# A Mamba-2 and mixture-of-experts layer on eight cores: two z slices in the LayerNorm stage, routing beside the rest of z, output weights as a bf16 copy in DRAM

### Which function is being tuned?

```python
xn = _layernorm(x, axis=-1)
x = x + attn(xn) + ffn(xn)

# attn: I = 4096, N = 128, HEADS = 64, P = 64, K = 4
zxbcdt = xn @ in_proj_w.T
z, xBC, dt = jnp.split(zxbcdt, [I, I + (I + 2 * N)], axis=-1)
xBC = silu(causal depthwise conv over 4 tokens of xBC + conv_b)
x, B, C = jnp.split(xBC, [I, I + N], axis=-1)
dt = jnp.clip(jax.nn.softplus(dt + dt_bias), 0, 100)
y = state-space scan of x, B, C, dt * A  + x * D
y = y * rsqrt(mean(y * y) + EPS) * silu(z) * norm_w
attn = y @ out_proj_w.T

# ffn: 8 experts of 1024 hidden columns, the best 2 for each token
logits = jnp.tanh(xn @ Wg1.T) @ Wg2.T
scores = softmax of the two largest logits, 0 elsewhere
h = silu(einsum('td,ehd->teh', xn, Wup) + bup)
ffn = einsum('te,teo->to', scores, einsum('teh,eoh->teo', h, Wdown) + bdown)
```

### What does the change do?

The LayerNorm stage (`phaseP`, in place of `phase0`) works with three buffers of x. ScalarE makes the bf16 copy and evicts the transposed activations, eight transposes to a bank instead of four; VectorE keeps sum, normalization, the rest (xn minus its bf16 copy) and the eviction of the rest. The router matmuls run on groups of 512 tokens instead of 128 and are evicted without tanh. TensorE multiplies each tile with z slices 0 and 1 as soon as it is transposed; their weights, those of dt and of the first two convolution tiles are loaded here by GpSimd's queue. In `phaseA`, one tanh covers all tokens, z has slices 2 to 7, and the routing work is cut into pieces that stand after certain z tiles (n counts from 0 to 95) on VectorE and TensorE; its tiles are cut from the convolution's buffer. In the expert stage GpSimd's queue copies the output weights from f32 to bf16 in DRAM in 16 pieces, one in each block and two in the last. `phaseD` loads the copy on SyncE's queue: the first slice in four pieces after the first tile of y, the rest after two more tiles.

```diff
+        self.wo16_h = self.dint("wo16", [4, 128, 32 * 512], BF16)
...
-        self.phase0()
+        self.phaseP()
...
 def phaseP: pool
+            for fs in range(2):
+                e.dma_start(wzp[fs][:, :].rearrange("p (k c) -> p k c", k=KT),
+                            winv[:, :, fs * 512:(fs + 1) * 512]).then_inc(s_wzp[fs], 16)
+            e.dma_start(self.wdt[:, :].rearrange("p (k c) -> p k c", k=KT),
+                        winv[:, :, FOUT - NH:FOUT]).then_inc(self.s_wdt, 16)
...
 def phaseP: tensor
+            def z(t):
+                e.wait_ge(s_evh, 2 * t + 2)
+                for fs in range(2):
+                    wb = wzp[fs][:, :].rearrange("p (k c) -> p k c", k=KT)
+                    if t == 0:
+                        e.wait_ge(s_wzp[fs], 16)
+                    else:
+                        e.wait_ge(s_zsilu, 2 * (t - 1) + fs + 1)
+                    for k in range(KT):
+                        m = e.matmul(pb[fs][:, :], self.xnT[:, k, t * 128:(t + 1) * 128],
+                                     wb[:, k], start=(k == 0), stop=(k == KT - 1))
+                    m.then_inc(s_zmm, 1)
...
+            for i in range(NTT + 1):
+                if i < NTT:
+                    e.wait_ge(s_xn, i + 1)
+                    if i >= 1:
+                        e.wait_ge(s_evh, 2 * i)
+                    transposes(4, xn_b[i % 2], s_trh)
+                if i >= 1:
+                    z(i - 1)
+                if i < NTT:
+                    e.wait_ge(s_lo, i + 1)
+                    if i >= 1:
+                        e.wait_ge(s_evl, 2 * i)
+                    transposes(6, lo_b[i % 2], s_trl)
+                if i >= 4 and i % 4 == 0:
+                    router(i // 4 - 1)
...
 def phaseP: vector
+            for i in range(NTT + 2):
+                if i < NTT:
+                    e.wait_ge(s_rstd, 2 * (i + 1))
+                    xb, sv = xt[i % 3], sta[i % 3]
+                    e.tensor_scalar(xb[:, :], xb[:, :], sv[:, 1:2], sv[:, 4:5],
+                                    ALU.subtract, ALU.mult).then_inc(s_xnf, 1)
...
+                if 1 <= i <= NTT:
+                    evict_rest(i - 1)
+                if i >= 2:
+                    weigh_z(i - 2)
+                if i < NTT:
+                    e.wait_ge(s_xn, i + 1)
...
+                    e.tensor_tensor(lo_b[i % 2][:, :], xt[i % 3][:, :], xn_b[i % 2][:, :],
+                                    ALU.subtract).then_inc(s_lo, 1)
+                if i + 1 < NTT:
+                    stats(i + 1)
...
 def phaseP: scalar
+            for i in range(NTT + 1):
+                if i < NTT:
+                    sv = sta[i % 3]
+                    e.wait_ge(s_st, ss(i, "nvar"))
+                    e.activation(sv[:, 4:5], sv[:, 3:4], AF.Ln, bias=self.epsc,
+                                 scale=-1.0).then_inc(s_rstd, 1)
+                    e.wait_ge(s_rstd, 2 * i + 1)
+                    e.activation(sv[:, 4:5], sv[:, 4:5], AF.Exp, scale=-0.5).then_inc(s_rstd, 1)
+                    e.wait_ge(s_xnf, i + 1)
...
+                    e.activation(xn_b[i % 2][:, :], xt[i % 3][:, :], AF.Copy).then_inc(s_xn, 1)
+                    if i + 1 < NTT:
+                        square(i + 1)
+                    for g in range(2):
+                        e.wait_ge(s_trh, 2 * i + g + 1)
+                        e.activation(self.xnT[:, g * 8:(g + 1) * 8, i * 128:(i + 1) * 128],
+                                     pb[4 + g][:, :].bitcast(BF16)
+                                     .rearrange("p (j c) -> p j c", j=8),
+                                     AF.Copy).then_inc(s_evh, 1)
+                if i >= 1:
+                    silu_z(i - 1)
...
 def phaseA: tensor
-            for fs in range(8):
+            for fs in range(2, 8):
...
+                    elif n == 4:
+                        e.wait_ge(s_tanh, 1)
...
+                    elif n == 18:
+                        e.wait_ge(s_sel, 1)
...
+                    if 50 <= n < 82:
+                        i = n - 50
+                        e.wait_ge(s_oh, 3 * (i + 1))
+                        e.matmul(pb[3][:, 0:2 * NHI], ohlo[i % 2], ohhi[i % 2],
+                                 start=(i == 0), stop=(i == 31)).then_inc(s_tm, 1)
...
 def phaseFB: pool
+            def cast_wo(n):
+                sl = slice(n % 4 * 4096, (n % 4 + 1) * 4096)
+                if n >= 1:
+                    e.wait_ge(self.s_wo16, 16 * n)
+                e.dma_start(self.wo16_h[n // 4, :, sl],
+                            self.wo_h[n // 4, :, sl]).then_inc(self.s_wo16, 16)
...
+                    if k == 4:
+                        cast_wo(a)
+                        if a == NBLK - 1:
+                            cast_wo(NBLK)
...
 def phaseD: sync
+            def weights(i):
+                sl = slice(i % 4 * 4096, (i % 4 + 1) * 4096)
+                e.dma_start(wslice(i // 4)[:, sl],
+                            self.wo16_h[i // 4, :, sl]).then_inc(s_wo[wo_sem(i)], 16)
+
+            e.wait_ge(self.s_wo16, 16 * 16)
             for tt in range(NTT):
                 b = tt % G
+                if tt == 1:
+                    for i in range(4):
+                        weights(i)
+                if tt == G:
+                    for i in range(4, 16):
+                        weights(i)
...
 def phaseD: pool
-            e.dma_start(wslice(0), self.wo_h[0]).then_inc(s_wo[0], 16)
...
-                if tt == 0:
-                    for i in range(1, 4):
-                        e.dma_start(wslice(i), self.wo_h[i]).then_inc(s_wo[i], 16)
```

More of the change, by code:

```diff
@@ L159, in phase0 @@
[L159 to L175, removed]
+        wzp = [self.sb(f"wzp{b}", [128, KT * 512], BF16, st) for b in range(2)]
@@ L177, in phase0 @@
+        zp = [self.sb(f"zp{b}", [128, 512], BF16, st) for b in range(2)]
+        nwp = self.sb("nwp", [128, 1024], F32, st)
         s_const = self.sem("const_loaded")
+        s_wg = self.sem("wg1_loaded")
         s_id16 = self.sem("id16_loaded")
[L179 to L185, removed]
@@ L197, in phase0 @@
-        pe = Count("trx0", "trl0", "trx1", "trl1", "trx2", "trl2", "trx3", "trl3", "gmm")
-        def sync(e):
+        s_nw = self.sem("p_nw_loaded")
+        s_wzp = [self.sem(f"wzp_loaded{b}") for b in range(2)]
+        s_x = [self.sem(f"x_loaded{b}") for b in range(3)]
+        s_prep = self.sem("p_dve_prep")
+        s_st = self.sem("ln_stats")
+        s_rstd = self.sem("ln_rstd")
+        s_xnf = self.sem("xn_f32")
+        s_sq = self.sem("x_squared")
+        s_xn = self.sem("xn_bf16")
@@ new lines, in phaseP @@
+        s_lo = self.sem("xn_rest")
+        s_xnst = [self.sem(f"xn_stored{b}") for b in range(2)]
+        s_trh = self.sem("xn_transposed")
+        s_evh = self.sem("xnT_evicted")
+        s_trl = self.sem("rest_transposed")
+        s_evl = self.sem("restT_evicted")
+        s_rt = self.sem("router_matmul")
+        s_rte = self.sem("router_evicted")
+        s_zmm = self.sem("p_z_matmul")
+        s_zsilu = self.sem("p_z_silu")
+        s_znw = self.sem("p_z_weighted")
+        s_zst = [self.sem(f"p_z_stored{b}") for b in range(2)]
@@ L206, in sync @@
[L206 to L216, removed]
@@ new lines, in router @@
+            def router(g):
+                lov = loT[g % 2][:, :].rearrange("p (k t) -> p k t", k=KT)
+                e.wait_ge(s_prep, 4)
+                e.wait_ge(s_evl, 8 * (g + 1))
+                if g >= 2:
+                    e.wait_ge(s_rte, g - 1)
+                for k in range(KT):
+                    xcol = self.xnT[:, k, g * 512:(g + 1) * 512]
+                    ps = pb[2 + g % 2][0:8, :]
+                    e.matmul(ps, w_hi[:, k], xcol, start=(k == 0), stop=False)
+                    e.matmul(ps, w_lo[:, k], xcol, start=False, stop=False)
+                    m = e.matmul(ps, w_hi[:, k], lov[:, k], start=False, stop=(k == KT - 1))
+                m.then_inc(s_rt, 1)
@@ L580, in phaseA, with cut @@
         ka = Count("ea", "ds", "btok", "gexp")
+        place = [0]
+        def cut(n, dt=F32):
+            words = n if dt != BF16 else (n + 1) // 2
+            v = cbuf[:, place[0]:place[0] + words]
+            place[0] += words
+            return v if dt == F32 else v.bitcast(dt)
+        iota, pcol, wg2 = cut(128), cut(16), cut(8)
+        lg, lg2, tmp, sco, rk, tot = [cut(128) for _ in range(6)]
+        oh = [cut(128) for _ in range(2)]
+        mx, base, cnt, ebf = cut(64), cut(17 * 8), cut(40), cut(NBLK)
+        cmpb, widf = cut(max(NBLK, 8) * 8), cut(NBLK * 8)
+        posf, posi, phl, tokf = cut(32), cut(64, I32), cut(64), cut(2 * NHI)
+        ones16, sut16, sel16 = [cut(128, BF16) for _ in range(3)]
+        ohlo = [cut(128, BF16) for _ in range(2)]
+        ohhi = [cut(2 * NHI, BF16) for _ in range(2)]
+        s_rc = self.sem("route_const_loaded")
+        s_tanh = self.sem("router_tanh")
+        s_g2 = self.sem("logits_matmul")
+        s_kd = self.sem("route_dve")
+        s_sel = self.sem("experts_selected")
```

(201 more changed lines are left out.)

522 lines of the change are left out of this document (195 added, 327 removed).

### What does the profiler show before the change?

The page is one execution under the profiler, slowest core; times in us unless marked ns, Lnnn a source line. Parts: engine busy times, 40 slices in busy tenths (PEclk is TensorE's granted clock), DMA queues, the critical chain, the costliest instruction groups (busy, mean ns, idle before and its releaser), DMA issues. The chain is left out here.

```text
span 3350.7 us, 44361 instructions; the slowest of 8 cores (3283.7 to 3350.7 us)
## 1 busy us (share of the span) xinstructions
PE 2765.8 (83%) x15298; PEld 1342.2 (40%) x15298; DVE 1386.8 (41%) x1382; ACT 1153.2 (34%) x1471; POOL 534.3 (16%) x461
## 2 busy tenths in 40 slices
PE   3444579899999999648998999999898982499999
PEld 2344234444444444224444444444444441144444
DVE  5554451111135555324554555545554531123333
ACT  2222112211122222236665666666666660000000
POOL 0000000000000000112333333333333311001110
PEclk7555689999999999869999999999999996699999
DMA  3221423533347777578999989999998958744441
GB/s 97 83 76 51 51 39 62 104 66 74 67 51 76 77 77 78 81 147 170 190 185 181 194 166 183 201 173 200 186 175 177 202 130 189 181 145 144 148 151 63
DMA packets 321828, 426.37 MB, mean 127 GB/s; under 512 B 165928, under 2 KB 229928, under 8 KB 316880
## 3 DMA queue, kind: packets, MB, share of 16 engines
q0 software_dynamic: 138128, 227.30, 41.7%
q1 hardware_dynamic: 171968, 162.68, 19.2%
q10 hardware_dynamic: 11520, 33.56, 2.8%
HBM read 494.70 MB, written 107.75 MB: 180 GB/s over the span
## 5 line engine op out<-in xcount | busy, mean ns | idle before, releaser
L1493 PE MATMUL psumAll<-wo_s,ygc 128*128 128x512 bf16 x2048 | 448.4, 381 | 67.1 <-DMA ygc<-ygt 67.1
L686 PE MATMUL psumAll<-wz,xnTb 128*128 128x512 bf16 x2048 | 456.5, 386 | 48.2 <-ACT z L759 48.2
L1152 PE MATMUL psumAll<-wring,hT 128*128 128x512 bf16 x1920 | 467.2, 388 | 28.0 <-ACT hT L1229 14.1
L662 PE MATMUL psumAll<-xnTb,wx 128*128 128x512 bf16 x2176 | 470.0, 379 | 1.2 <-ACT z L759 1.2
L1137 PE MATMUL psumAll<-xgT,wring 128*128 128x512 bf16 x1920 | 449.6, 389 | 24.4 <-DVE xgT L1292 24.1
L785 DVE SCALAR_TENSOR_TENSOR cacc<-psumAll,convw_s,cacc 128x2047 f32<-128x2047 f32 (+2 forms) x102 | 239.6, 2349 | 246.4 <-ACT cacc L730 239.3
L1493 PEld LDWEIGHTS psumAll<-wo_s,ygc 128*128 128x128 bf16 x2048 | 200.0, 98 | 314.9 <-issue 79.2
L686 PEld LDWEIGHTS psumAll<-wz,xnTb 128*128 128x128 bf16 x2048 | 202.0, 99 | 300.8 <-issue 70.0
L662 PEld LDWEIGHTS psumAll<-xnTb,wx 128*128 128x128 bf16 x2176 | 212.8, 98 | 258.4 <-issue 2.1
L1137 PEld LDWEIGHTS psumAll<-xgT,wring 128*128 128x128 bf16 x1920 | 185.4, 100 | 253.7 <-issue 57.9
L1152 PEld LDWEIGHTS psumAll<-wring,hT 128*128 128x128 bf16 x1920 | 177.7, 99 | 239.5 <-issue 67.2
(11 more groups left out here) (195 smaller groups left out, 3092.9 us busy)
## 6 DMA issues: line engine op xcount, KB each, us to landing
ysl<-yst SPq DMA_DIRECT2D x240, 128.0 KB
wx<-winT POOLq DMA_DIRECT2D x34, 512.0 KB, 8.3
xt<-x SPq DMA_DIRECT2D x16, 1024.0 KB, 5.6
wz<-winT POOLq DMA_DIRECT2D x8, 2048.0 KB, 23.5
zs<-z SPq DMA_DIRECT2D x128, 128.0 KB, 1.9
xts<-xt SPq DMA_DIRECT2D x32, 512.0 KB, 8.1
xq<-xts SPq DMA_DIRECT2D x64, 256.0 KB, 9.0
zq<-zs SPq DMA_DIRECT2D x64, 256.0 KB, 10.1
```

The source lines that it names most:

```text
L662: mm = e.matmul(pb[q + n][:, :], wb[:, k], self.xnT[:, k, n * 512:(n + 1) * 512], start=(k == 0), stop=(k == KT - 1))
L686: m = e.matmul(pb[tt % 2][:, :], self.xnT[:, k, tt * 128:(tt + 1) * 128], wb[:, k], start=(k == 0), stop=(k == KT - 1))
L1152: m = e.matmul(pb[2 + u % 2][:, :], hT[:, j * SB + i * 128:j * SB + (i + 1) * 128], w[:, j % 4], start=(j == 0), stop=(j == 7))
L1493: m = e.matmul(pb[n % 4][:, :], ygc[b][:, j * 128:(j + 1) * 128], wslice(dsl)[:, j * 512:(j + 1) * 512], start=(j == 0), stop=(j == 31))
```

### What were the times without the change?

| | |
|---|---|
| time, median of 3 runs | 3352.87 us (3348.55 to 3380.9) |
| the profiled execution's own time | 3352.3 us |
| its span, slowest core (5) | 3350.7 us |
| spans of the eight cores | 3283.7 to 3350.7 us |
| TensorE busy over the span | 2765.8 us (83%) |
| VectorE, ScalarE, GpSimd busy | 1386.8, 1153.2, 534.3 us |
| mean granted clock of TensorE | 0.908 |
| a table load of ScalarE in the LayerNorm stage | 1.283 us |
| x tile (1024 KB) from issue to landing | 5.6 us |

### What was predicted before the run?

The prediction saw no engine full before the projections, and TensorE waiting for weights in the output stage. Its terms: 3353 - 114 - 60 + 15 - 70 + 20 = 3144 us, given as 3135 for better overlap; range 3060 to 3210 us.

### Faster or slower?

New time over old: 0.949, so faster.

The changed kernel took 3187.4 us (median of 4 runs, 3180.16 to 3205.51) against 3357.6 us before (median of 4 runs): a ratio of 0.949, 95% interval 0.943 to 0.956. The profiled execution took 3191.13 us, its slowest core (3) 3189.6 us. Medians from here on leave out executions in which a whole die ran at a lower clock.

A forecast was written before the change was run, and what follows sets the result against it.

The forecast's parts named there:

- no engine was full: Before the projections: TensorE busy 141 and VectorE 170 of 325 us in the LayerNorm stage, about 20 us per 128-token tile.
- Two z slices out of the projections: 114 us less: Projection stage: 512 z matmuls at 0.223 us each leave it, taking 114 us out.
- the LayerNorm stage ends near 330 us, 60 us less: LayerNorm stage: z(0) from about 60 us, then 15 more rounds, ending near 330 us instead of 390.
- Passing the tile costs about 17 us a round: LayerNorm stage, each tile: 12.5 us of TensorE plus about 4 us of hand-over and table loads, about 17 us.
- may overlap better: LayerNorm tile rounds: possible better overlap, for which the forecast went from 3144 to 3135 us.
- Routing returns about 15 us: Routing beside the rest of z: its small matmuls and waits add about 15 us there.
- The last stage gains 70 us: Output stage: bf16 weight slices come ahead of use; of 110 us of waiting about 40 stay, 70 us less.
- The copies cost the expert stage about 20 us: Expert stage: weight casts add perhaps 6 points to DMA engines 0.87 busy, and 20 us of waits for gathers.
- slower outcome: LayerNorm clock near 0.6 (120 us more) and casts costing 110 us in the expert stage: about 3375 us; slower, chance 0.02.

### Why the prediction came out right, and which of its terms did not

The prediction said 3135 us (3060 to 3210); the kernel took 3187.4 us, a gain of 170 where 218 were forecast. Four of its five terms came out within 11 us of what the runs give, and one, the cost of the weight copies, was too small by 73 us.

**The main cause.** The gain comes from the new division of work in the LayerNorm stage and from routing beside z. With the two z slices put back into the projections the kernel took 3165 us, and its LayerNorm stage ended at 195 us instead of 393 before, while the dt-to-z part took 553 us instead of 549. That is 194 us, more than the whole gain. From the trace of the kernel before, the tiles ran until 345 us and routing with the wait for dt's weights from 345 to 393: so some 150 us of it are the shorter tile rounds (20.48 us before; without z 9.6 us, and 13.3 us in a round with router matmuls) and 48 us are routing, which beside z costs about 4 us.

The prediction only said that no engine was full. The trace of the kernel before shows what its rounds stood behind: ScalarE took the tanh of a tile's router sums, and waited 14.65 us for TensorE to make them, ahead of the squares of the next tile and its reciprocal root; the tanh and the root each stood behind a table load. So a tile's normalization began only when the tile ahead was through the router.

```profile
110.33 1.28 ACT L443 ACT_TABLE_LOAD   x1 [14.65 <-PE psumAll L483]
...
130.81 1.28 ACT L443 ACT_TABLE_LOAD   x1 [14.65 <-PE psumAll L483]
```

Over the 16 tiles this wait was 229.6 us. The changed stage has no tanh in its rounds and takes the squares of the next tile right behind the bf16 copy. Which part of the new division gives how much of the 150 us, no run separates.

**"Two z slices out of the projections: 114 us less", and "the LayerNorm stage ends near 330 us, 60 us less".** Both numbers were met: the slices alone take 120 us out of the projections (553 against 433 us), and the stage ended 58 us sooner (335 us). Taken as terms of a sum they were right; as reasons they were not. The prediction took the z matmuls for work in holes of a stage that was long anyway. The stage without z ends at 195 us, so the two slices cost 140 us there and save 120 in the projections: they make the kernel 22 us slower (3187.4 against 3165 us).

**"Passing the tile costs about 17 us a round."** A round took 17.2 us (19.9 us in the rounds with router matmuls, one in four). Size and parts are as forecast (12.5 us of TensorE and 4 us of hand-over): by an estimate from the 75% of the time that TensorE was busy, it worked about 13 us of a round and waited about 4. The chain is what the prediction named in outline: ScalarE's Silu waits for the tile's 9 us of z matmuls, behind it come a table load (1.28 us) and the reciprocal root, behind that VectorE's normalization (1.35 us), the bf16 copy (1.91 us) and the transpositions (1.87 us), and then the next z matmuls. What the prediction took as given was the order of ScalarE's work: with the Silu one tile later, all z work still in the stage, the round took 12.3 us, the stage ended at 278 us and the kernel took 3125 us. TensorE's granted clock followed: between 100 and 260 us it was 0.96 with TensorE busy 88% of the time, against 0.85 in the changed kernel with 75%. The same matmuls waited less and ran at a higher clock, so here the low clock came with the waiting; without z the rounds of 9.6 us ran at a clock of 0.70. The prediction then took 9 us off its sum of 3144 us because rounds "may overlap better"; they did not.

**"Routing returns about 15 us."** It cost about 4 us, within the scatter.

**"The last stage gains 70 us."** Right: the stretch from the experts to the end fell by 73 us. In place of 110 us of waits behind casting loads, 36 us are left.

**"The copies cost the expert stage about 20 us."** This is the term that was mis-sized. With the copy alone undone the expert stage took 1241 us, against 1334 us with it: 93 us. That is near the 110 us that the prediction kept for its slower outcome, whose other half, a clock near 0.6 in the LayerNorm stage, did not come (0.85). The prediction took 6 points of DMA share for 6 points of a slack that the stage does not have; the share rose from 0.89 to 0.94, and TensorE waited for what came late. One way is shown: ScalarE puts expert results into a ring of four buffers, and its wait for a buffer to be stored went from 88 us without the copies to 216 us with them; behind it TensorE waits for ScalarE's results and its decay activations, 83.5 us instead of 23.7 (all means of eight cores). With six buffers TensorE's two waits fell to 38.5 us, but its wait for gathered rows rose by 27 us and the stage fell by 23 us only. With the same bytes in four times as many pieces the stage took 1335 us. So neither the ring nor the size of a piece is most of the price. That the bytes as such are it is argued from these two runs and from the nearly full DMA engines; no run moved the same bytes without the cast or from another queue. About a third of the 93 us is not in the three waits (153 us with the copies, 92 us without) and stays unexplained in detail; on the slowest cores the granted clock was 0.93 with the copies and 0.95 without, and TensorE was busy 18 us longer, which may be part of it.

The Trainium skill (DMA: Bandwidth & Descriptors, "Issuing engines are not separate DMA queues") says that transfers issued by different engines run on the same 16 DMA engines and interleave. The trace agrees: copies issued on GpSimd's queue delayed stores of SyncE's queue, and TensorE's wait behind these stores went from 3.0 to 38.4 us. The same page ("Queues, rings and completion order") says that a DMA engine takes turns between its queues packet by packet. By that the length of a single copy should not matter, and the stage took 1334 us with 16 pieces and 1335 us with 64, though TensorE's wait behind the stores fell from 38.4 to 26.8 us and that for gathered rows rose from 69.5 to 85.4 us.

So the copy as a whole gave nothing: 93 us in the expert stage against 75 us from there to the end, and 3184 us without it against 3187.4 us with it. It is the place that makes it so, in good part: with the copies beside z, where the DMA share was 0.35, the kernel took 3129 us; there they cost 37 us, again through late stores (ScalarE's wait for z's stores went from 117 to 233 us, TensorE's for ScalarE's copies of z from 35 to 61 us).

**The sum.** With the measured terms in place of its own the prediction's sum gives 3353 - 120 - 58 + 4 - 73 + 93 = 3199 us, close to the 3187.4 us measured. So it was right in its terms but for the copies, and it is a wide range that holds the result: the 73 us missing there would nearly fill the 75 us above its 3135, and routing and z came out 17 us better than forecast together.

### What carries over to other kernels?

A term can have the right size and the wrong reason: "work moved into a waiting stage" has to be held against what that stage would take without the work, and here it cost 140 us to save 120. In a stage of small hand-overs, look for the engine whose program order puts a result for the next tile behind a wait for this one; here that was the router's tanh in the kernel before and the Silu of z in the changed one, and moving the Silu by one tile shortened the stage by 57 us. No run joined this with the copies beside z. And a transfer moved off one stage is paid in the other by what shares the DMA engines with it: at a share of 0.89, 16 copies of 1 MB cost 93 us, more than the 75 us that they saved behind it.

### What did the runs show of the hardware?

A change of ScalarE's table took 1.28 us and little more: the Silu ends at 244.45 us, the load starts at 244.46 and the logarithm at 245.76. The Trainium skill (ScalarE: Activation LUTs, "What ACT_TABLE_LOAD costs") gives about 1283 ns for the load, which the trace shows too, and 2.66 us for the whole switch with a drain. That drain does not show here: the next instruction starts 1.30 us after the load does.

The bf16 weights came in at 314 to 418 GB/s at a full DMA share, where the casting loads of the kernel before had moved 180 to 270 GB/s (from 2780 to 2900 us of its trace, at a DMA share of 0.93 to 1.07). The profile counts the bytes that a transfer writes (4096 KB for a weight slice of 128 by 16384 bf16 numbers), and a casting load reads twice as many from DRAM, so these are rates of arrival. These two rows are from the start of the output stage of the changed kernel (columns as above):

```profile
2700.00:2720.00 20.00, 3.57 (x8) 1.02 (x8) 6.99 (x3) 0.00 (x0) 1.87 (x2) 0.50 1.00 314
...
2740.00:2760.00 20.00, 19.88 (x92) 8.62 (x91) 11.18 (x7) 0.00 (x0) 6.90 (x4) 1.00 1.02 418
```
